# State-space scan on one Trainium2 core: products issued as four groups of 32 stationary columns

## The edit

Every product of the scan is issued as four with 32 stationary columns each, whose results go to partitions 0 to 31, 32 to 63, 64 to 95 and 96 to 127 of the same PSUM bank. For the end states each of the four streams only the two channels (128 columns) whose states lie in its 32 partitions; the other products stream what they did. With only two channels in a quadrant, VectorE keeps the right one with a tensor_scalar and a scalar_tensor_tensor of 64 columns in place of a mask of 512 and a reduction of 512 to 64. The matrices are read in place, so that ScalarE's copies of them are gone, and ScalarE takes over the copy of the outputs (512 columns for a group) from VectorE.

```diff
--- before.py
+++ after.py
@@ -481,13 +481,14 @@
         with ExitStack() as sc:
             TS = B * C
             toep = [sb(f"toep{u}", [P, R, P], scope=sc) for u in range(U)]
-            mats = [sb(f"mats{u}", [P, 3, P], scope=sc) for u in range(U)]
+            QR = 2
+            Q = QR * N
+            QUADS = P // Q
+            odd = sb("odd", [P, QR], scope=sc)
             ends = [sb(f"ends{u}", [P, TS], scope=sc) for u in range(U)]
-            endm = [sb(f"endm{u}", [P, R, TS], scope=sc) for u in range(U)]
+            endm = [sb(f"endm{u}", [P, TS], scope=sc) for u in range(U)]
             carry = [sb(f"carry{u}", [P, R, TS], scope=sc) for u in range(U)]
             s_toep = [sem(f"p2_toep{u}") for u in range(U)]
-            s_m = sem("p2_matrices")
-            s_mo = sem("p2_out_matrix")
             s_e = sem("p2_end_products")
             s_em = sem("p2_ends_masked")
             s_er = sem("p2_ends")
@@ -501,7 +502,7 @@
             def by_chunk(ap, c):
                 return ap.rearrange("p (b c) -> p b c", c=C)[:, :, c]
 
-            s2 = dict(matrices=s_m, out_matrix=s_mo, ends_ps=s_e, masked=s_em, ends=s_er, carry_ps0=s_c1[0], carry_ps1=s_c1[1],
+            s2 = dict(ends_ps=s_e, masked=s_em, ends=s_er, carry_ps0=s_c1[0], carry_ps1=s_c1[1],
                       carried0=s_c2[0], carried1=s_c2[1], spread=s_cb, out_ps=s_y, kept=s_yc)
 
             class Group:
@@ -549,29 +550,24 @@
                 def _(act):
                     def body(g, steps):
                         for v in steps:
-                            at = g.i * U + v
-                            src = states_of[:, at:at + 1, :, :] if isinstance(g.i, int) else states_of[:, bass.ds(at, 1), :, :]
-                            g.done("carry_ps1", v - U)
-                            nc.scalar.activation(mats[v][:, 0:TO_OUT, :].unsqueeze(1), src[:, :, 0:TO_OUT, :], ACT.Copy).then_inc(s_m, 1)
-                            g.done("out_ps", v - U)
-                            nc.scalar.activation(mats[v][:, TO_OUT:, :].unsqueeze(1), src[:, :, TO_OUT:, :], ACT.Copy).then_inc(s_mo, 1)
-                    groups(act, body)
+                            if g.exists(v - 4):
+                                g.done("out_ps", v - 4)
+                                nc.scalar.activation(g.channels(v - 4), ps[:, 4 + v % U, 0:R * TS].rearrange("p (r t) -> p r t", r=R), ACT.Copy).then_inc(s_yc, 1)
+                    groups(act, body, back=4)
 
                 @block.vector
                 def _(dve):
+                    nc.vector.tensor_reduce(odd[:, :], k("group_of").rearrange("p (j q) -> p q j", q=QR), AX.X, ALU.add)
                     for u in range(U):
                         last = nc.vector.memset(carry[u][:, :, :], 0.0)
                     last.then_inc(s_z, 1)
+                    dve.wait_ge(s_z, 1)
 
                     def body(g, steps):
                         for v in steps:
-                            if g.exists(v - 4):
-                                g.done("out_ps", v - 4)
-                                nc.vector.tensor_copy(g.channels(v - 4), ps[:, 4 + v % U, 0:R * TS].rearrange("p (r t) -> p r t", r=R)).then_inc(s_yc, 1)
                             if g.exists(v):
                                 g.done("ends_ps", v)
-                                nc.vector.tensor_tensor(endm[v][:, :, :], ps[:, v, 0:R * TS].rearrange("p (r t) -> p r t", r=R),
-                                                        k("group_of").unsqueeze(2).to_broadcast([P, R, TS]), ALU.mult).then_inc(s_em, 1)
+                                nc.vector.tensor_scalar(endm[v][:, :], ps[:, v, 0:TS], odd[:, 0:1], None, ALU.mult).then_inc(s_em, 1)
                             for j in range(2):
                                 u = (v - 1 - j) % U
                                 if g.exists(v - 1 - j):
@@ -580,9 +576,10 @@
                                                             ALU.add).then_inc(s_c2[j], 1)
                             if g.exists(v):
                                 g.done("masked", v)
-                                nc.vector.tensor_reduce(ends[v][:, :], endm[v][:, :, :].rearrange("p r t -> p t r"), AX.X, ALU.add).then_inc(s_er, 1)
+                                nc.vector.scalar_tensor_tensor(ends[v][:, :], ps[:, v, TS:QR * TS], odd[:, 1:2], endm[v][:, :], ALU.mult, ALU.add).then_inc(s_er, 1)
                             if g.exists(v - 2):
                                 u = (v - 2) % U
+                                g.done("out_ps", v - 6)
                                 g.done("carried1", v - 2)
                                 for c in range(1, C):
                                     src = by_chunk(ends[u][:, :], c - 1)
@@ -591,33 +588,43 @@
                                         src.unsqueeze(1).to_broadcast([P, R, B]),
                                         k("group_of").unsqueeze(2).to_broadcast([P, R, B]), ALU.mult)
                                 last.then_inc(s_cb, 1)
-                    groups(dve, body, back=4)
+                    groups(dve, body, back=2)
 
                 @block.tensor
                 def _(pe):
                     pe.wait_ge(s_z, 1)
+
+                    def matrix(g, v, which, j):
+                        return states_of[:, g.i * U + v, which, j * Q:(j + 1) * Q]
 
                     def body(g, steps):
                         for v in steps:
                             if g.exists(v):
                                 g.done("carried1", v - 4)
-                                g.done("matrices", v)
-                                nc.tensor.matmul(ps[:, v, 0:R * TS], mats[v][:, TO_STATE, :], g.channels(v), start=True, stop=True).then_inc(s_e, 1)
+                                for j in range(QUADS):
+                                    last = nc.tensor.matmul(ps[j * Q:(j + 1) * Q, v, 0:QR * TS], matrix(g, v, TO_STATE, j), g.channels(v, QR * j, QR),
+                                                            start=True, stop=True)
+                                last.then_inc(s_e, 1)
                             for j in range(2):
                                 u = (v - 1 - j) % U
                                 if g.exists(v - 1 - j):
                                     g.done("carried0" if j else "ends", v - 1 - j)
-                                    nc.tensor.matmul(ps[:, u, j * B:(j + 1) * B], mats[u][:, CARRY, :], by_chunk(ends[u][:, :], j),
-                                                     start=True, stop=True).then_inc(s_c1[j], 1)
+                                    for quad in range(QUADS):
+                                        last = nc.tensor.matmul(ps[quad * Q:(quad + 1) * Q, u, j * B:(j + 1) * B], matrix(g, v - 1 - j, CARRY, quad),
+                                                                by_chunk(ends[u][:, :], j), start=True, stop=True)
+                                    last.then_inc(s_c1[j], 1)
                             if g.exists(v - 3):
                                 u = (v - 3) % U
+                                g.done("kept", v - 7)
                                 g.done("spread", v - 3)
-                                g.done("out_matrix", v - 3)
                                 pe.wait_ge(s_toep[u], g.value(16, 16 * ((v - 3) // U) + 16))
-                                nc.tensor.matmul(ps[:, 4 + u, 0:R * TS], mats[u][:, TO_OUT, :], carry[u][:, :, :], start=True, stop=False)
+                                for quad in range(QUADS):
+                                    nc.tensor.matmul(ps[quad * Q:(quad + 1) * Q, 4 + u, 0:R * TS], matrix(g, v - 3, TO_OUT, quad), carry[u][:, :, :],
+                                                     start=True, stop=False)
                                 for r in range(R):
-                                    last = nc.tensor.matmul(ps[:, 4 + u, r * TS:(r + 1) * TS], toep[u][:, r, :], g.channels(v - 3, r, 1),
-                                                            start=False, stop=(r == R - 1))
+                                    for quad in range(QUADS):
+                                        last = nc.tensor.matmul(ps[quad * Q:(quad + 1) * Q, 4 + u, r * TS:(r + 1) * TS], toep[u][:, r, quad * Q:(quad + 1) * Q],
+                                                                g.channels(v - 3, r, 1), start=False, stop=(r == R - 1))
                                 last.then_inc(s_y, 1)
                     groups(pe, body, back=3)
         ssm.close()
```

## What the kernel has to compute

```python
gate = sigmoid(einsum('bld,ed->ble', x, Wg) + bg)
xg = x * gate
def step(s, xt):                      # s: (B, D, 16)
    s = einsum('bdn,dnm->bdm', s, A) + xt[..., None] * Bp
    y = einsum('bdn,dn->bd', s, Cp) + Dp * xt
    return s, y
_, ys = scan(step, zeros((B, D, 16)), moveaxis(xg, 1, 0))
y = moveaxis(ys, 0, 1) + xg           # then a layer norm
...
```

## Where the time went without the edit

| what | value |
|---|---|
| time, median of 3 | 1064.08 us (1062.0 to 1064.76) |
| profiled execution: its own time / its span | 1064.73 us / 1061.3 us |
| mean granted TensorE clock | 0.915 |
| TensorE busy, weight loads | 885.8 us (83%), 691.7 us (65%) |
| VectorE, ScalarE, GpSimd busy | 859.0 us (81%), 632.0 us (60%), 566.0 us (53%) |

### Profiler output for the unedited kernel

How to read it: one execution, slowest core, us unless ns; L and a number is a source line. 1 busy time by engine, 2 the same in 40 slices (tenths; PEclk the granted TensorE clock), 3 DMA queues, 4 the chain that set the end, 5 groups by cost and what they waited for, 6 DMA issues and landing times.

```text
span 1061.3 us, 21074 instructions
## 1 busy us (share of the span) xinstructions
PE 885.8 (83%) x6543; PEld 691.7 (65%) x6543; DVE 859.0 (81%) x2222; ACT 632.0 (60%) x1720; POOL 566.0 (53%) x567
## 2 busy tenths in 40 slices
PE   4998699539999994999999999998309999999910
PEld 3995467425444543888888888887108888888810
DVE  1776888798999876768999999999737888888848
ACT  1356711198999536657878777765506666666610
POOL 2121000275778333443588888888763766766730
PEclk9998999859999996999999999999559999999965
DMA  7100054223232313200011111111124223322258
GB/s 186 33 2 6 3 155 124 82 71 121 90 136 82 127 72 112 51 2 9 19 37 45 35 37 42 34 37 45 46 92 137 87 87 97 97 87 87 66 194 306
DMA packets 72001, 84.37 MB, mean 79 GB/s; under 512 B 18182, under 2 KB 59841, under 8 KB 69716
## 3 DMA queue, kind: packets, MB, share of 16 engines
q1 hardware_dynamic: 51988, 60.06, 18.5%
q0 software_dynamic: 8704, 18.11, 5.1%
q10 hardware_dynamic: 11200, 4.87, 1.6%
HBM read 59.33 MB, written 23.67 MB: 78 GB/s over the span
## 4 chain that ended last, share of the span: by engine, by line
PE 48%; DVE 6%; DMA 2%; issue 2%; POOL 1%; ACT 1%; SPq 1%; DVEq 0%; POOLq 0%; ACTq 0%
PE ps L2349 11%; PE ps L2111 10%; PE ps L2368 6%; PE ps L2127 3%; PE ps L2189 2%; PE ps L2102 2%; PE ps L2334 1%; PE ps L2248 1%; PE ps L2228 1%; PE ps L2122 1%; PE ps L2073 1%; PE ps L2088 1%; POOL rows_of L1396 1%; PE ps L2176 1%; DVE x_tok L2045 1%
## 5 line engine op out<-in xcount | busy, mean ns | idle before, releaser
L1387 POOL TENSOR_TENSOR kvb<-qk,v 128x1024 f32<-128x1024 f32 x64 | 126.8, 1985 | 74.9 <-DVE qk L1771 50.3
L1396 POOL DMA_INDIRECT rows_of<-payb,posu x128 | 144.6, 1129 | 40.6 <-issue 27.1
L1032 PE MATMUL ps<-masked,ew 128*128 128x512 f32 x256 | 129.9, 622 | 4.1 <-DVE masked L960 3.5
L2111 PE MATMUL ps<-con,kvb 128*128 128x128 f32 x1024 | 126.0, 276 | 0.0
L2111 PEld LDWEIGHTS ps<-con,kvb 128*128 128x128 f32 x1024 | 119.4, 192 | 1.0 <-issue 1.0
L1421 POOL DMA_INDIRECT parts<-h,dest x72 | 74.1, 1030 | 53.3 <-ACT h L1673 31.6
L960 DVE TENSOR_TENSOR masked<-f_t,wide 128x512 f32<-128x512 f32 x128 | 88.2, 707 | 9.7 <-PE ps L1032 9.4
L1747 DVE TENSOR_TENSOR qc<-ps,qk 128x1024 f32<-128x1024 f32 x64 | 78.0, 1219 | 18.0 <-PE ps L2111 17.5
L1421 POOL DMA_INDIRECT parts<-gx,dest x72 | 74.6, 1036 | 26.8 <-issue 23.6
L1664 ACT ACTIVATE nrm<-qk 128x512 f32<-128x512 f32 x72 | 45.4, 631 | 72.5 <-DVE qk L2021 72.5
L2368 PE MATMUL ps<-w,f_t 128*128 x576 | 76.1, 275 | 0.0
(11 more groups left out here) (350 smaller groups left out, 2390.4 us busy)
## 6 DMA issues: line engine op xcount, KB each, us to landing
wide<-hot_dram SPq DMA_DIRECT2D x16, 1024.0 KB, 4.6
kvb<-rows_of SPq DMA_DIRECT2D x72, 132.0 KB, 2.2
toep<-taps_dram SPq DMA_DIRECT2D x16, 512.0 KB, 3.7
out_dram<-x_tok ACTq DMA_DIRECT2D x16, 256.0 KB, 5.6
rows<-rows_dram SPq DMA_DIRECT2D x16, 192.0 KB, 3.1
kvb<-parts SPq DMA_DIRECT2D x6, 512.0 KB, 7.1
rows<-rows_dram SPq DMA_DIRECT2D x16, 128.0 KB, 4.5
xg<-in_w_dram SPq DMA_DIRECT2D x1, 2048.0 KB, 10.2
```

What stands on the lines that cost most here:

```text
L1032: nc.tensor.matmul(ps[:, w % 2, :], ew0[:, e, :], masked[e % 4][:, :], start=False, stop=(e == E - 1)).then_inc(s["product"], 1)
L1387: nc.gpsimd.tensor_tensor(kv[g % KB][:, :, :].rearrange("p e (h d) -> p e h d", h=H), k_in, v_in, ALU.mult).then_inc(s["kv"], 1)
L1396: nc.gpsimd.indirect_dma_start(rows_of, bass.IndirectOffsetOnAxis(ap=posu[w % 2][:, slot, t:t + 1], axis=0), pay[w % PB][:, t, :], None).t ...
L2111: last = nc.tensor.matmul(cum(g)[:, e, :], kv[g % KB][:, e, :], k("upto"), start=True, stop=True)
```

## On the chip

Change in run time: -1.5%.

The changed kernel takes 1047.68 us (median of 6, 1047.13 to 1048.99) against 1063.73 us (median of 6, 1062.0 to 1064.76) for the kernel before in the same series: a ratio of 0.9853, with a 95% interval of 0.984 to 0.9866. That is 16 us faster. The profiled execution took 1046.45 us, its span is 1044.6 us (1061.3 us before).

A forecast was written before the change was run, and what follows sets the result against it. TensorE was taken to bound the stage. Savings of 0.68 (end product), 0.6 (Toeplitz) and 0.1 (carries) sum to 1.4 us a step, 22 us over 16 steps, counted as 20: 1044 us, range 1035 to 1057.

The forecast's parts named there:

- The bound: In the changed stage TensorE is the limit: 39.50 of 40 us busy, VectorE 34.35 us, DMA share 0.40.
- The end product: First part of TensorE's step: 0.24 us for 0.92, 0.68 less, with four column groups side by side.
- The carried states: Part of TensorE's step after the carries: no gain, staying near 0.94 us.
- The carries: Part of TensorE's step after the end product, 0.36 us before: 0.1 us less.
- The Toeplitz products: Last part of TensorE's step: 16 passes of 0.06 to 0.08 us, about 1.1 us for 1.73, 0.6 less.
- a bound by issue: Rival in the Toeplitz part: 64 pairs take 1.96 us, some 0.5 us still gained a step, 1056 us; no separate chance.
- The sum: Over TensorE's step: 1.4 us less, a new step of about 2.6 us; 20 us counted over 16 steps.

## Afterwards

### Why the prediction was right, and where its terms were off

The main cause of the outcome: products in four groups of 32 stationary columns run side by side, and TensorE, which was the bound of the stage at 3.95 us a step, needs 2.10 us for the same step. About 0.86 us of the gain of 1.85 is given back, since the straight-line code of TensorE now arrives too slowly: it stops once every 256 instructions, 9.3 us of idle time in the stage. What is left is 0.99 us a step over eleven steps, 4.0 us in the filling and 1.8 us at the end: 16.7 us of span, 1047.68 us for 1063.73 us.

- **The bound was right.** TensorE was 39.50 of 40 us busy in the stage, so whatever made its step shorter moved the end. VectorE, 34.35 us of 40 before, has 17.06 us in 30 after the change and ends nothing.
- **The end product was sized right.** The forecast gave it 0.24 us for 0.92; it takes 0.22. It streams a quarter of the columns, with four groups side by side.
- **The carried states stayed,** at 0.86 us against the forecast of near 0.94. This is the plainest sign that the groups run side by side: four groups of 512 streamed columns take no longer than the one full-width product did.
- **The carries were mis-sized.** Forecast 0.1 us less; they fell from 0.36 to 0.12 us. A pass with 16 columns streamed went from 0.09 us at full width to 0.03 us for all four groups. It fits that the full-width pass cost its weight load, and that loads of 32 columns run side by side like the products; no run tried the load alone.
- **The Toeplitz products were mis-sized the same way.** Forecast about 1.1 us; they take 0.90 undisturbed, 0.056 us for a pass of four groups, where the full-width pass of 128 stationary and 64 streamed columns took 0.108. The reason given for that price, the 128-column weight load, agrees with it but is not proven: with two groups of 64 the 16 passes take 1.03 us, the change from one form to the other included.
- **The supply of instructions was missing.** The prediction named a bound by issue, 64 pairs of load and matmul in 1.96 us, as the way to a smaller gain (its own rate, 0.24 us for 8 pairs, makes it 1.92). TensorE issues them in 0.90 us, so that bound isn't there. The real one is further back: once every 256 instructions TensorE stops for 0.3 to 1.9 us in the middle of work with no wait, and the stops end 3.9 us apart on average. Before the change a step had 48 loads and matmuls, and 256 instructions lasted 21 us; now it has 192 and they last 2.8. The instruction queue moved twelve packets of 16 KB in the stage, and nine successive stops each end 2.2 to 2.7 us after one of them. Three runs bear it out. With the output products in two groups of 64 (120 loads and matmuls a step) the stops are gone, TensorE is busy 32.00 of 32 us and the kernel takes 1039.06 us. With only the Toeplitz products back at full width (96 a step) they are gone too; that kernel took 1055.58 us, part of it at the lower clock. With 32 extra waits a step on a semaphore long reached, the stops come every 115 to 119 matmuls instead of every 127 or 128, and the kernel takes 1057.53 us.
- **The first explanation of the stops fell.** I took them for instructions held up behind the Toeplitz loads. With the loads cut from 512 to 64 KB a group, which leaves out seven of eight matrices and gives other outputs, the stops still sum to 7.7 us (9.3 with full loads) and the kernel takes 1044.94 us. So the loads have a part of 1.6 us in the stops and 2.7 us in the time; the same cut in the kernel before changes nothing (1063.66 us).
- **The sum came out near by luck: its errors cancel.** Forecast 2.6 us a step, measured 2.96: 0.5 less than forecast from the terms above, 0.86 more from the stops. Over the stage the forecast was 20 us, measured 16.7: 10.9 over eleven steps, 4.0 in the filling, 1.8 at the end. 1044 us was forecast, 1047.68 measured, within the range of 1035 to 1057.

The Trainium skill, page "Runtime: NRT & Kernel Launch", section "Instruction fetch mechanics", says that each engine's instructions come in blocks of 16 KiB, 256 instructions, by a DMA queue of its own. The traces agree: 127 matmuls with their loads between stops, and 12 instruction packets of 16 KB in this stage against 4 before. The same section calls the cost of crossing a block "mostly hidden". With two groups of 64, where packets come 4.7 to 5.5 us apart, it is hidden; in the changed kernel, at 2.8 us of work a block, it isn't, and the measurement decides. The page "TensorEngine Tiling (Array Packing)", section "Tiling Modes", says that changing the tiling mode drains the engine. Both runs with two such changes a step are longer than their parts, which fits: 2.42 us for 2.10 with two groups of 64, though there the products differ too, and 3.27 us for the 2.95 summed from parts with full-width Toeplitz products. Neither shows a drain by itself.

What sets the pace of about 3.9 us for a block is open. The dates of the packets divide it into 2.2 to 2.7 us from a packet to the end of the stop and 1.0 to 2.3 us from there to the next packet, and the 0.9 to 1.3 us that a packet takes are the smaller part; what fills the rest no run here separates. Nor was the move of the copies to ScalarE, or the masks alone, tried by itself; at 17 of 30 us VectorE is far from the bound, and with the copy (0.69 us a step) added it would have some 2.4 us in a step of 2.96. In which share the smaller mask and the quartered end product need each other was not asked.

### What to carry to other kernels

Where a product streams few columns under a full-width weight load, or uses only a block diagonal of its result, four column groups can about halve its time on TensorE (1.73 to 0.90 us for the Toeplitz products) or do better (0.92 to 0.22 us for the end product); here they needed neither more PSUM nor other operands. But count the instructions as well: when 256 of them (loads, matmuls and separate waits) hold little work over a long stretch, straight-line code becomes the limit. Here 2.8 us of work a block brought stops that end 3.9 us apart, and about 5 us a block brought none; nothing in between was tried but the run with added waits (about 3 us of work a block, stops 4.3 us apart). A coarser form, two groups of 64, does the same work with half the instructions and cost little here (1.03 us for 0.90 with 64 columns streamed, 0.91 for 0.86 with 512). A stop with no releaser, in the middle of a product, that returns after the same number of instructions is how this looks in a timeline.

### What the runs showed of the hardware that was not expected

- Blocks of 256 instructions reached TensorE 3.92 us apart on average where they were used faster, by the ends of the stops: 3.33 to 4.81 us one by one in the changed kernel, 3.61 to 4.26 us (3.85 on average) with 64 KB loads at a DMA share of 0.14, and 4.31 us on average with added waits.
- A stop ends 2.2 to 2.7 us after the date of an instruction packet in the changed kernel, 2.3 to 2.8 us with 64 KB loads.
- 64 weight loads and 64 matmuls were issued in 0.90 us, 7 ns for an instruction, at full clock.
- With the Toeplitz products at full width between products in four groups, the granted clock stayed at 1.2 GHz (0.50) until about 157 us with TensorE busy 16.00 of 16 us, while the kernel before and the changed one had 2.4 GHz from 137.5 and 139.5 us on. Why is not shown. In the run with added waits it fell back to 0.50 from 150 to 153 us, after a stop of 2.72 us that ended at 148.43; after the changed kernel's longest stop, 1.85 us, it stayed at 1.00.
